# Eight-core attention and expert layers: sine as a polynomial on VectorE, one table load, row scaling on ScalarE, a weight cast on VectorE

## The chip, the cores and the metric

The kernel runs on all 8 cores of one Trainium2 chip. Each core computes 128 of the 1024 rows of the output, from its own inputs and a copy of all weights, and exchanges nothing with the others. The time is that of the slowest core, in device microseconds (us).

## The reference

```python
x = x + L0_xattn(layernorm(x), ctx_1024)          # energy = (ctx Wq + bq)(ctx Wk + bk)^T; softmax; attention applied to x's channels
x = x + L0_ffn(layernorm(x))                      # 8 experts, top 2 by softmax, silu(gate) * up, and a shared expert
x = x + L1_xattn(layernorm(x), ctx_1024, pos)     # 32 heads of 8; queries and keys turned by cos/sin of pos * freq
x = x + L1_ffn(layernorm(x))                      # 8 experts, top 2, gelu(x w1 + b1) w2 + b2, and a shared expert

def apply_axial_rope(x, pos):
    freqs = ROPE_BASE ** (-jnp.arange(half) / half)
    ang = pos[..., :, None] * freqs
    cos, sin = jnp.cos(ang), jnp.sin(ang)
    x1, x2 = (xr[..., 0], xr[..., 1])
    return jnp.stack([x1 * cos - x2 * sin, x1 * sin + x2 * cos], axis=-1)
```

x is (4, 256, 256), the context (4, 256, 128), the positions (4, 256, 2), all float32; experts have widths 176 (first layer) and 128 (second).

## The kernel before, in words

Every engine has one program, written out by hand in the order in which it runs, and the engines meet at semaphores: an instruction's `then_inc` raises one, a `wait_ge` ahead of an instruction holds everything behind it in that engine's row. `link` on VectorE makes each small instruction wait for the one before it. The numbers below are line numbers of the profile.

*Start.* VectorE makes 24 angles per row (position x frequency + phase), brings them into one turn (L1053 to L1059), ScalarE takes their sine with its own function table (L798, L800) and then loads the table with the exponential (L801). GpSimd waits for the angles before its later memsets. TensorE multiplies context by two weights (L457, L458), VectorE adds the biases (qT L1061, kT L1065), TensorE makes the energies (L463), and a softmax and two transposes give the first attention, xa (L1088).

*First feed-forward.* xn_b (L1092) is the centred and scaled xa. Weights come as float32 and are split into a float16 high and low part, high on ScalarE (L786, L794), low on GpSimd (L380, L385) or, for two pieces, on VectorE (`split0`, L1008). The hidden width of 1760 is cut into five slabs: TensorE makes gate and up values (L505), ScalarE tanh (L836), VectorE the products (`gated`, L1014; L1118), TensorE turns them (`turn0`, L520) and multiplies by the down weights (L533). Two slabs share each buffer, so the third slab of TensorE waits for the products of the first.

*Second attention.* GpSimd turns the keys by the angles once the sines and the keys are there (`rotate`, L286 to L298), TensorE transposes them (L546), the sync engine copies them into a zeroed tensor by 12 DMAs. xb (L1125) is the feed-forward's result, xn_q (L1131) its centred rows; a Newton chain of 1-column instructions (L1136, L1137) gives the inverse root. VectorE turns two parts of the queries, GpSimd the third. Eight groups of four heads follow: natural-order logits for the maximum (L608; VectorE's L1162), transposed logits (L630), exponential (ScalarE L898), values (L646). VectorE copies the results (`take_values`, L1147), TensorE turns them back (`back`, L658), VectorE divides, and Y1 plus the residual is xc (L1174).

*Second feed-forward.* Its weights are split by GpSimd in four halves, each high then low (L399, L404), from the time the queries are made on; the router's weights gate_h and gate_l by VectorE (L1163, L1166) behind the last maximum. The hidden width of 1280 is ten chunks in seven pieces (two of one chunk, three of two, two of one). For each: TensorE products, `normed` on VectorE, `gelu` on ScalarE, `weighted` on VectorE for expert pieces, a high part (ScalarE `high1`, L937; VectorE for the last two), a low part (GpSimd L423; VectorE for the last two), and `down1` on TensorE.

Where TensorE would stand idle it multiplies a constant tile (`stirred`, L432).

## Time and profile before

| what | us |
|---|---|
| median of 3 runs | 86.15 (85.08 to 86.19) |
| the profiled execution's own time | 86.38 |
| its span, slowest core (core 2) | 84.6 |
| spans of the 8 cores | 77.5 to 84.6 |
| busy on core 2: TensorE, VectorE, GpSimd, ScalarE | 67.4, 57.2, 51.8, 43.3 |

The span is from the first to the last instruction of a core; the time holds what lies around it too. All views below are of core 2 unless they name another.

### The profile page before, as it was taken

Reading aid. Unit: us, or ns where it says so; the run is one execution under the profiler, and the core shown is the slowest. Engines: PE = TensorE matmul, PEld = TensorE weight load, DVE = VectorE, ACT = ScalarE, POOL = GpSimd, SP = SyncE. Lnnn points to the kernel's source line nnn. Section 1 sums busy time; section 2 is a strip of 40 time slices with the busy share of each in tenths; the row PEclk is TensorE's granted clock in tenths of the full one; section 3 lists DMA queues with packets and bytes.
Section 4 is the critical chain, followed back from the end, with each engine's and each line's share of the span. In section 5 each row is a group of like instructions: output and inputs, shape, how many; then the busy total and the mean of one; then the engine's idle time right before and its main releaser. Section 6 shows DMA issues by size and latency. Waiting matters only on the chain.

```text
span 84.6 us, 1584 instructions; the slowest of 8 cores (77.5 to 84.6 us)
## 1 busy us (share of the span) xinstructions
PE 67.4 (80%) x542; PEld 43.9 (52%) x542; DVE 57.2 (68%) x178; ACT 43.3 (51%) x107; POOL 51.8 (61%) x62
## 2 busy tenths in 40 slices
PE   3996794999959999987286999994059988899770
PEld 1254351586627798854023676662055642798450
DVE  4498899888396522278998558889950527895760
ACT  4226891997942524194105657885005366197700
POOL 7428199999599994082899999999900000021800
PEclk9999999999999999999965579999655799999999
DMA  1979999999989888733231000000000000000001
GB/s 16 306 174 259 299 313 323 321 311 359 295 256 237 191 198 231 253 132 91 58 96 32 0 8 0 0 0 8 0 0 0 0 0 0 8 4 0 0 0 62
DMA packets 5706, 10.23 MB, mean 121 GB/s; under 512 B 601, under 2 KB 4290, under 8 KB 5698
## 3 DMA queue, kind: packets, MB, share of 16 engines
q1 hardware_dynamic: 5554, 10.09, 42.4%
q8 instruction: 4, 0.07, 0.3%
q10 hardware_dynamic: 144, 0.04, 0.3%
q14 instruction: 4, 0.03, 0.1%
HBM read 9.47 MB, written 0.13 MB: 114 GB/s over the span
## 4 chain that ended last, share of the span: by engine, by line
PE 49%; DVE 28%; issue 8%; ACT 7%; DMA 4%; POOL 1%; DVEq 0%
PE bank L505 8%; PE bank L533 7%; PE bank L646 5%; PE bank L630 5%; PE bank L608 5%; DMA tok_s<-in_tok 4%; DVE qa L1162 3%; PE bank L658 3%; DVE gate_h L1163 2%; DVE newton_q L1136 2%; PE bank L274 2%; PE bank L276 2%; PE bank L275 2%; PE bank L520 2%; PE bank L668 2%
## 5 line engine op out<-in xcount | busy, mean ns | idle before, releaser
L898 ACT ACTIVATE hid_h<-bank 128x512 f32<-128x512 f32 x16 | 9.6, 606 | 8.1 <-PE bank L630 8.1
L423 POOL TENSOR_TENSOR hid_l<-hid_l 128x256 f16<-128x256 f32 (+1 forms) x5 | 2.9, 581 | 16.2 <-ACT hid_l L937 16.2
L1162 DVE TENSOR_REDUCE qa<-bank 128x4 f16<-128x1024 f32 x8 | 9.7, 1227 | 3.2 <-PE bank L608 3.2
L399 POOL TENSOR_TENSOR w_h<-w_s,zero 128x1280 f16<-128x1280 f32 x4 | 9.4, 2353 | 3.4 <-DMA w_s<-in_w 3.4
L432 PE MATMUL bank<-stir 128*128 128x512 f16 x30 | 9.6, 429 | 1.3 <-POOL stir L364 1.3
L404 POOL TENSOR_TENSOR w_l<-w_s,w_h 128x1280 f16<-128x1280 f32 x4 | 10.4, 2610 | 0.2
L385 POOL TENSOR_TENSOR hid_l<-hid_s,hid_h 128x768 f16<-128x768 f32 (+1 forms) x6 | 9.2, 1554 | 1.3 <-ACT hid_h L786 1.3
L630 PEld LDWEIGHTS bank<-qmT,kz 128*128 128x128 f16 x64 | 5.6, 117 | 2.6 <-issue 1.0
L630 PE MATMUL bank<-qmT,kz 128*128 128x128 f16 x64 | 6.8, 255 | 0.1
L533 PE MATMUL bank<-down_s,act0T 128*128 128x256 f32 (+1 forms) x28 | 6.7, 379 | 0.0
L608 PE MATMUL bank<-kz,qT 128*128 128x512 f16 x16 | 6.2, 488 | 0.2 <-ACT qT L888 0.2
L646 PE MATMUL bank<-hid_h,va 128*32 128x128 f32 x128 | 6.1, 316 | 0.0
L786 ACT CAST hid_h<-hid_s 128x768 f16<-128x768 f32 (+1 forms) x8 | 6.0, 776 | 0.0
L658 PE MATMUL bank<-tok_s,hid_h 128*128 128x128 f32 x8 | 2.4, 396 | 4.1 <-DVE hid_h L1147 4.1
L533 PEld LDWEIGHTS bank<-down_s,act0T 128*128 128x128 f32 (+1 forms) x28 | 5.0, 190 | 0.5
L432 PEld LDWEIGHTS bank<-stir 128*128 128x128 f16 x30 | 3.1, 106 | 3.9 <-POOL stir L364 1.3
L380 POOL TENSOR_TENSOR hid_l<-hid_s,hid_h 128x384 f16<-128x384 f32 x4 | 3.6, 912 | 2.2 <-ACT hid_h L794 2.2
L836 ACT ACTIVATE half<-bank,half_factor 128x384 f32<-128x384 f32 (+1 forms) x5 | 2.8, 560 | 3.8 <-PE bank L505 3.7
L505 PE MATMUL bank<-hid_h,xnT_h_b 128*128 128x384 f16 (+1 forms) x20 | 4.6, 312 | 0.1
L1014 DVE SCALAR_TENSOR_TENSOR both<-half,bank 128x384 f32<-128x384 f32 (+1 forms) x5 | 2.6, 516 | 3.1 <-ACT half L836 3.1
L505 PE MATMUL bank<-hid_h,xnT_l_b 128*128 128x384 f16 (+1 forms) x20 | 4.7, 314 | 0.0
L505 PE MATMUL bank<-hid_l,xnT_h_b 128*128 128x384 f16 (+1 forms) x20 | 4.6, 312 | 0.0
(238 smaller groups left out, 173.1 us busy)
## 6 DMA issues: line engine op xcount, KB each, us to landing
hid_s<-in_hid SPq DMA_DIRECT2D x4, 768.0 KB, 10.3
w_s<-in_w SPq DMA_DIRECT2D x2, 1280.0 KB, 18.7
down_s<-in_down SPq DMA_DIRECT2D x1, 896.0 KB, 17.2
down_s<-in_down SPq DMA_DIRECT2D x1, 768.0 KB, 16.3
att_s<-in_att SPq DMA_DIRECT2D x1, 517.0 KB, 12.1
hid_s<-in_hid SPq DMA_DIRECT2D x1, 448.0 KB, 14.6
ctx_s<-in_ctx SPq DMA_DIRECT2D x1, 257.0 KB, 3.3
att_s<-in_att SPq DMA_DIRECT2D x1, 256.0 KB, 11.4
```

What stands on the lines that cost most here:

```text
L385: g.tensor_tensor(hid0_l[:, part], hid0_s[:, part], hid0_h[:, part], ALU.subtract).then_inc(hid0_low[s], 1)
L399: g.tensor_tensor(high, src, zero[:].to_broadcast(list(src.shape)), ALU.add).then_inc(w_high, 1)
L404: g.tensor_tensor(rest_of, src, high, ALU.subtract).then_inc(low, 1)
L432: mm(bank[:, k, 0:512], stir[:, 0:P], stir[:], start=True, stop=True)
L505: last = mm(place, rows["b"][:, c * P:(c + 1) * P], part, start=(kind == 0 and c == 0), stop=(kind == len(kinds) - 1 and c == DC - 1))
L533: last = mm(Y0, act0T[0:m, c], down0_s[0:m, c], start=(c == 0), stop=(c == NC0 - 1))
L608: last = mm(natural_place(g)[:, 2 * k:2 * k + 2], qT1[:, g], kz[:, 2 * k:2 * k + 2, g], start=True, stop=True)
L630: last = mm(logits_place(i)[:, j, t], kz[:, 2 * k + j, g, t * P:(t + 1) * P], qmT[:, g], start=True, stop=True)
L646: last = mm(place[r, at:at + P], va[:, t, HG * g + j], wT[:, (2 * g + j // 2) % WRING, j % 2, t], start=(t == 0), stop=(t == KT - 1))
L786: copy(hid0_h[:, piece0(s, k)], hid0_s[:, piece0(s, k)]).then_inc(hid0_high[s], 1)
L898: act(wT[:, i % WRING].rearrange("p j t q -> p (j t q)"), logits_place(i).rearrange("p j t q -> p (j t q)"), ACT.Exp, scale=SCALE).then_in ...
L1162: v.tensor_reduce(qa[:, HG * g:HG * (g + 1), MAXROW], natural_place(g), X, ALU.max, negate=True).then_inc(nmax_ready, 1)
```

## The change

1. *Sine.* The reduction to one turn and the sine leave the start. A polynomial of degree 13, `sines`, runs on VectorE between the two low parts it makes in the first feed-forward; its intermediate values lie in PSUM. ScalarE loads one table less, and GpSimd no longer waits for the angles.
2. *Start.* ScalarE adds the key's bias.
3. *Rows.* VectorE makes only -mean x rstd (`less_b`), ScalarE scales and shifts the rows xn_b; its first cast of slab 1 goes behind the transposes' high copies, the second behind their row copies.
4. *First feed-forward.* The low part (3, 1) moves behind slab 1's products.
5. *Second attention.* GpSimd splits the router's weights, then waits for xn_q before the first weight half. VectorE casts the last half of w2 between its two copies of results.
6. *Second feed-forward.* High parts 2, 3 and 6 are made by VectorE, 0, 1, 4 and 5 by ScalarE; all low parts but the last by GpSimd; TensorE turns the rows of weights ahead of piece 5.
7. *Stirring.* 5 for 4 ahead of xn_b's transposes, 3 for 1 ahead of xn_q's, 4 for 3 ahead of the first queries, 3 new ahead of the first maximum's transpose.

```diff
@@ GpSimd
-            pool.wait_ge(ang_ready, 1)
...
+            pool.wait_ge(tok_loaded, 16)
+            g.tensor_tensor(gate_h[:], gate_w[1], zero[:].unsqueeze(2).to_broadcast([P, DC, E]), ALU.add).then_inc(gate_split, 1)
+            pool.wait_ge(gate_split, 1)
+            g.tensor_tensor(gate_l[:], gate_w[1], gate_h[:], ALU.subtract).then_inc(gate_split, 1)
+            pool.wait_ge(xn_ready["q"], 1)
             high_part(0)
...
             for n in range(1, len(splits)):
-                high_part(n)
+                if n < len(splits) - 1:
+                    high_part(n)
                 low_part(n)
@@ ScalarE
-            act(spare[:, 1:2], spare[:, 0:1], ACT.Sin)
-            sc.wait_ge(ang_ready, 1)
-            act(trig[:], ang[:], ACT.Sin).then_inc(trig_ready, 1)
             act(spare[:, 2:3], spare[:, 0:1], ACT.Exp)
+            sc.wait_ge(qk0_psum, 2)
+            act(kT0[:], K0, ACT.Identity, bias=bk).then_inc(k0_ready, 1)
...
+            sc.wait_ge(less_b_ready, 1)
+            act(xn["b"][:], xa[:], ACT.Identity, scale=rstd["a"][:, 0:1], bias=less_b[:]).then_inc(xn_ready["b"], 1)
+
+            turn_high("b")
             split0(1, 0)
-
-            turn_high("b")
+            turn_rows("b")
             split0(1, 1)
-            turn_rows("b")
@@ VectorE
+            def sines():
+
+                link(v.tensor_scalar(TURNS, ang[:], 1.0 / (TWO_PI_HI + TWO_PI_LO), ROUND, ALU.mult, ALU.add))
+                link(v.tensor_scalar(TURNS, TURNS, -ROUND, None, ALU.add))
+                for part in (TWO_PI_HI, TWO_PI_LO):
+                    link(v.scalar_tensor_tensor(ang[:], TURNS, -part, ang[:], ALU.mult, ALU.add))
+                link(v.tensor_scalar(ANG, ang[:], 1.0, None, ALU.mult))
+                link(v.tensor_tensor(SQUARE, ANG, ang[:], ALU.mult))
+                link(v.tensor_scalar(series[:], SQUARE, SINE[-1], None, ALU.mult))
+                for term in reversed(SINE[1:-1]):
+                    link(v.scalar_tensor_tensor(series[:], series[:], term, SQUARE, ALU.add, ALU.mult))
+                v.scalar_tensor_tensor(trig[:], series[:], SINE[0], ANG, ALU.add, ALU.mult).then_inc(trig_ready, 1)
...
-            link(v.tensor_scalar(less_b[:], sum_b[:], -1.0 / D, None, ALU.mult))
-            v.tensor_scalar(xn["b"][:], xa[:], less_b[:, 0:1], rstd["a"][:, 0:1], ALU.add, ALU.mult).then_inc(xn_ready["b"], 1)
+            v.tensor_scalar(less_b[:], sum_b[:], -1.0 / D, rstd["a"][:, 0:1], ALU.mult, ALU.mult).then_inc(less_b_ready, 1)
...
-                if s == 0:
+                if s == 1:
                     split0(3, 1)
-                if s == 1:
+                    sines()
                     split0(4, 1)
...
-            v.tensor_copy(gate_h[:], gate_w[1]).then_inc(gate_split, 1)
-            link(v.tensor_tensor(eps_c[:], rstd["q"][:], rstd["q"][:], ALU.mult))
-            dve.wait_ge(gate_split, 1)
-            v.tensor_tensor(gate_l[:], gate_w[1], gate_h[:], ALU.subtract).then_inc(gate_split, 1)
-            link(v.tensor_scalar(eps_c[:], eps_c[:], -0.5 * EPS, None, ALU.mult))
-            for piece in range(len(PIECES) - 1):
-                take_values(piece)
+            link(v.tensor_scalar(eps_c[:], rstd["q"][:], rstd["q"][:, 0:1], -0.5 * EPS, ALU.mult, ALU.mult))
+            take_values(0)
+            dve.wait_ge(w2_loaded, 16)
+            v.tensor_copy(w2_h[:, NC1 // 2:].rearrange("p c n -> p (c n)"),
+                          w2_s[:, NC1 // 2:].rearrange("p c n -> p (c n)")).then_inc(last_high, 1)
+            take_values(1)
...
             weighted(2)
+            high1(2)
             normed(5)
             weighted(3)
+            high1(3)
+            normed(6)
             weighted(4)
-            normed(6)
             weighted(5)
-            split1(5)
             weighted(6)
-            split1(6)
+            high1(6)
+            low1(6)
```

The order of VectorE in the first feed-forward before, from behind slab 0's products to slab 2's (both and act are a slab's gate and product, hid_l a low part of weights, the operands in PSUM are called bank):

```order
L1008 TENSOR_TENSOR hid_l<-hid_s,hid_h 128x768
L1014 SCALAR_TENSOR_TENSOR both<-half,bank 128x384
L1118 SCALAR_TENSOR_TENSOR act<-both,comb,bank 128x144
L1118 SCALAR_TENSOR_TENSOR act<-both,comb,bank 128x176
L1118 SCALAR_TENSOR_TENSOR act<-both,comb,bank 128x64
L1008 TENSOR_TENSOR hid_l<-hid_s,hid_h 128x448
L1014 SCALAR_TENSOR_TENSOR both<-half,bank 128x384
L1118 SCALAR_TENSOR_TENSOR act<-both,comb,bank 128x112
L1118 SCALAR_TENSOR_TENSOR act<-both,comb,bank 128x176
L1118 SCALAR_TENSOR_TENSOR act<-both,comb,bank 128x96
```

and with the change, from the last product of slab 1 on:

```order
L1136 SCALAR_TENSOR_TENSOR act<-both,comb,bank 128x64
L1021 TENSOR_TENSOR hid_l<-hid_s,hid_h 128x768
L1061 TENSOR_SCALAR bank<-ang 128x24
L1062 TENSOR_SCALAR bank<-bank 128x24
L1064 SCALAR_TENSOR_TENSOR ang<-bank,ang 128x24 x2
L1065 TENSOR_SCALAR bank<-ang 128x24
L1066 TENSOR_TENSOR bank<-bank,ang 128x24
L1067 TENSOR_SCALAR series<-bank 128x24
L1069 SCALAR_TENSOR_TENSOR series<-series,bank 128x24 x5
L1070 SCALAR_TENSOR_TENSOR trig<-series,bank 128x24
L1021 TENSOR_TENSOR hid_l<-hid_s,hid_h 128x448
L1027 SCALAR_TENSOR_TENSOR both<-half,bank 128x384
```

Slab 1's products (the first row is their last) now stand ahead of the first low part. Behind it come the thirteen instructions of the sine, the second low part and slab 2's products.

GpSimd before, from the last rows of the key rotation (ka) to the third part of the queries (qa); w_h is the high part of a weight half:

```order
L295 TENSOR_TENSOR turned<-turn_sin,turn_cos 128x32x4
L297 CAST ka<-turned 128x32x8
L298 TENSOR_TENSOR ka<-turned,ka 128x32x8
L399 TENSOR_TENSOR w_h<-w_s,zero 128x1280
L286 TENSOR_TENSOR turn_cos<-hid_l,trig 128x128
L286 TENSOR_TENSOR turn_sin<-hid_l,trig 128x128
L294 TENSOR_TENSOR qa<-turn_cos,turn_sin 128x16x4
L295 TENSOR_TENSOR qa<-turn_sin,turn_cos 128x16x4
L294 TENSOR_TENSOR turned<-turn_cos,turn_sin 128x16x4
```

and with the change:

```order
L299 TENSOR_TENSOR turned<-turn_sin,turn_cos 128x32x4
L301 CAST ka<-turned 128x32x8
L302 TENSOR_TENSOR ka<-turned,ka 128x32x8
L414 TENSOR_TENSOR gate_h<-tok_s,zero 128x16
L416 TENSOR_TENSOR gate_l<-tok_s,gate_h 128x16
L402 TENSOR_TENSOR w_h<-w_s,zero 128x1280
L290 TENSOR_TENSOR turn_cos<-hid_l,trig 128x128
L290 TENSOR_TENSOR turn_sin<-hid_l,trig 128x128
L298 TENSOR_TENSOR qa<-turn_cos,turn_sin 128x16x4
L299 TENSOR_TENSOR qa<-turn_sin,turn_cos 128x16x4
```

The two parts of the router's weights stand between the keys and the first weight half.

VectorE before, behind the rotation of the queries (the eight maxima, then the router's weights, then the two copies of results, called hid_h):

```order
L1162 TENSOR_REDUCE qa<-bank 128x4 x8
L1163 CAST gate_h<-tok_s 128x16
L1164 TENSOR_TENSOR eps_c<-rstd_q 128x1
L1166 TENSOR_TENSOR gate_l<-tok_s,gate_h 128x16
L1167 TENSOR_SCALAR eps_c<-eps_c 128x1
L1147 COPY hid_h<-bank 128x512
L1147 COPY hid_h<-bank 128x256
```

and with the change:

```order
L1180 TENSOR_REDUCE qa<-bank 128x4 x8
L1181 TENSOR_SCALAR eps_c<-rstd_q 128x1
L1165 COPY hid_h<-bank 128x512
L1184 CAST w_h<-w_s 128x1280
L1165 COPY hid_h<-bank 128x256
L1173 RECIPROCAL orec<-bank 128x16
```

The two router rows have left, one cast of half of w2 has come between the two copies.

## Rows read from the trace of the kernel before

**Rows 1.** Cores: span in us and mean granted TensorE clock.
```profile
core 1: 77.5 us, clock 1.000
core 2: 84.6 us, clock 0.919
...
core 5: 82.7 us, clock 0.955
```

**Rows 2.** Windows, core 2: length, busy us (instructions) by engine, granted clock, DMA share, GB/s.
```profile
44.00:46.00 2.00, 1.25 (x9) 0.80 (x9) 2.00 (x2) 0.69 (x3) 2.00 (x1) 0.50 0.23 58
62.00:64.00 2.00, 1.74 (x18) 1.47 (x22) 0.54 (x2) 0.59 (x2) 0.00 (x0) 0.50 0.00 0
```

**Rows 3.** Timeline, core 2, attention's end: start, us, engine line operation [idle before <-releaser].
```profile
55.58 1.23 DVE L1162 TENSOR_REDUCE qa<-bank 128x4 f16<-128x1024 f32 x1 [0.38 <-PE bank L608]
...
56.38 2.32 POOL L399 TENSOR_TENSOR w_h<-w_s,zero 128x1280 f16<-128x1280 f32 x1
...
56.72 2.01 DVE L1163 CAST gate_h<-tok_s 128x16 f16<-128x16 f32 x1
...
57.52 0.65 PE L646 MATMUL bank<-hid_h,va 128*32 128x128 f32 x16
...
58.78 2.60 POOL L404 TENSOR_TENSOR w_l<-w_s,w_h 128x1280 f16<-128x1280 f32 x1
58.84 2.58 DVE L1166 TENSOR_TENSOR gate_l<-tok_s,gate_h 128x16 f16<-128x16 f32 x1
...
62.26 0.69 PE L658 MATMUL bank<-tok_s,hid_h 128*128 128x128 f32 x2 [4.10 <-DVE hid_h L1147]
...
69.44 0.42 DVE L1174 SCALAR_TENSOR_TENSOR xc<-bank,xb_bout 128x256 f32<-128x256 f32 x1 [1.55 <-PE bank L668]
```

**Rows 4.** Timeline, core 1, the same place.
```profile
56.90 0.44 PE L658 MATMUL bank<-tok_s,hid_h 128*128 128x128 f32 x2 [2.30 <-DVE hid_h L1147]
...
62.37 0.42 DVE L1174 SCALAR_TENSOR_TENSOR xc<-bank,xb_bout 128x256 f32<-128x256 f32 x1 [1.55 <-PE bank L668]
```

**Rows 5.** Timeline, core 2, TensorE at the start.
```profile
5.07 0.69 PE L458 MATMUL bank<-ctx_s 128*128 128x256 f32 x2
...
7.09 1.10 PE L463 MATMUL bank<-kT,qT 128*128 128x256 f32 x4 [0.89 <-DVE kT L1065]
```

**Rows 6.** Timeline, core 2, the scaled rows, and ScalarE's square.
```profile
11.32 2.65 POOL L380 TENSOR_TENSOR hid_l<-hid_s,hid_h 128x384 f16<-128x384 f32 x3 [0.16 <-ACT hid_h L794]
...
13.13 0.99 DVE L1092 TENSOR_SCALAR xn_b<-xa,less_b,rstd_a 128x256 f32<-128x256 f32 x1
...
36.16 0.51 ACT L876 ACTIVATE hid_l<-xb,less_q 128x256 f32<-128x256 f32 x1
```

**Rows 7.** Timeline, core 2, a 24-column instruction and the first feed-forward.
```profile
4.66 0.18 DVE L1055 TENSOR_SCALAR turns<-ang 128x24 f32<-128x24 f32 x1
...
22.46 0.96 DVE L1008 TENSOR_TENSOR hid_l<-hid_s,hid_h 128x768 f16<-128x768 f32 x1 [1.49 <-ACT hid_h L786]
...
24.34 0.62 POOL L286 TENSOR_TENSOR turn_cos<-k_s,trig 128x256 f32<-128x256 f32 x1
...
24.84 0.55 PE L520 MATMUL bank<-tok_s,act 128*128 128x128 f32 x3 [1.04 <-DVE act L1118]
...
28.47 0.49 PE L520 MATMUL bank<-tok_s,act 128*128 128x128 f32 x3
...
32.11 0.67 POOL L298 TENSOR_TENSOR ka<-turned,ka 128x256 f16<-128x256 f32 x1
...
35.25 1.06 PE L546 MATMUL bank<-ident,ka 128*128 128x128 f16 x16
```

**Rows 8.** Timeline, core 2, the first weight half and the Newton chain.
```profile
36.17 2.47 POOL L399 TENSOR_TENSOR w_h<-w_s,zero 128x1280 f16<-128x1280 f32 x1 [3.38 <-DMA w_s<-in_w]
...
37.35 1.30 DVE L1136 SCALAR_TENSOR_TENSOR newton_q<-rstd_q,nhalf_q 128x1 f32<-128x1 f32 x1
```

**Rows 9.** Timeline, core 2, GpSimd's last low parts.
```profile
79.07 1.34 POOL L423 TENSOR_TENSOR hid_l<-hid_l 128x256 f16<-128x256 f32 x2 [0.22 <-ACT hid_l L937]
```

More of the change, by code:

```diff
@@ L138, in xattn_moe_kernel @@
         act0T = sb("act0T", P, NC0, P)
-        ang, turns, trig = (sb(n, P, 3 * HD) for n in ("ang", "turns", "trig"))
+        ang, series, trig = (sb(n, P, 3 * HD) for n in ("ang", "series", "trig"))
         k_s = sb("k_s", P, KT, D)
@@ L221, in xattn_moe_kernel @@
         GATE_F0 = bank[:, 4, 0:E]
+        TURNS, ANG, SQUARE = (bank[:, 7, (i + 1) * 32:(i + 1) * 32 + 3 * HD] for i in range(3))
         K1, V1 = (bank[:, k].rearrange("p (t d) -> p t d", t=KT) for k in (5, 6))
@@ L416, in _ @@
             for n in range(1, len(splits)):
-                high_part(n)
+                if n < len(splits) - 1:
+                    high_part(n)
                 low_part(n)
-            for n, piece in enumerate(PIECES1[:LATE]):
-                pool.wait_ge(act1T_high, n + 1)
-                g.tensor_tensor(act1T_l[:, piece], act1T[:, piece], act1T_h[:, piece], ALU.subtract).then_inc(act1T_low, 1)
+            for n, piece in enumerate(PIECES1):
+                if n in LOW_BY_DVE1:
+                    continue
+                pool.wait_ge(act1T_high[n], 1)
+                g.tensor_tensor(act1T_l[:, piece], act1T[:, piece], act1T_h[:, piece], ALU.subtract).then_inc(act1T_low[n], 1)
         @block.tensor
@@ L936, in high1 @@
                 sc.wait_ge(act1T_ready, n + 1)
-                copy(act1T_h[:, piece], act1T[:, piece]).then_inc(act1T_high, 1)
+                copy(act1T_h[:, piece], act1T[:, piece]).then_inc(act1T_high[n], 1)
             sc.wait_ge(ntop_ready[1], 1)
```

60 lines of the change are left out of this document (29 added, 31 removed).

## The prediction

> **What bounds the kernel now.** I read the cores first. The time is that of the slowest core, core 2 with 84.6 us, and core 1 does the same work in 77.5 us at full TensorE clock [rows 1]. The reader is to see that seven microseconds lie between cores with one program, and that the granted clock goes with them. Next the windows: core 2 runs at 0.50, TensorE's 1.2 GHz level, around 45 us and again around 63 us [rows 2]. Then the timeline where TensorE idles longest, at the end of the attention [rows 3]. VectorE ends its last maximum at 55.58 + 1.23 = 56.8. Then come two tiny instructions of 16 columns, the two halves of the gate's weights: the cast takes 2.01 us and ends at 58.73, where GpSimd's w_h ends (56.38 + 2.32 = 58.70), and the subtraction takes 2.58 us and ends at 61.42, where GpSimd's w_l ends (61.38). So both were held by GpSimd's work on the weights. Behind them in VectorE's row stands the copy of the attention's results. TensorE ends its values at 57.52 + 0.65 = 58.2 and stands 4.10 us, until 62.26, and after it runs at half clock. Core 1 has the same stall, 2.30 us, at full clock [rows 4]. From the first transpose to xc core 2 needs 69.44 - 62.26 = 7.2 us, core 1 62.37 - 56.90 = 5.5 us.
>
> The other stages are chains: start, normalisation, feed-forward with TensorE nearly full, rotations, eight maxima, experts. All terms below are for core 2's profiled execution, then carried to the time.
>
> **Start.** Removed: five of seven 24-column angle instructions ahead of the query copy, one Sin, one table load; the key copy goes to ScalarE. The keys' matmul ends at 5.07 + 0.69 = 5.76, and the energies start at 7.09, after waiting 0.89 us on that copy [rows 5]. ScalarE adding a bias over 256 columns out of PSUM isn't in the trace; its square over 256 columns, with a bias too, took 0.51 [rows 6]. With a hop between engines that gives energies at 6.3, **-0.8** (bounds -0.5 and -1.0). GpSimd's wait on the angles goes as well; its memsets are early either way.
>
> **Normalised rows on ScalarE.** The scaling took 0.99 us on VectorE and ended just behind GpSimd's low parts, which ran from 11.32 for 2.65 us [rows 6]. ScalarE takes about 0.51 (the square) plus a hop: **-0.4** (bounds 0 and -0.6). But ScalarE's first 768-column cast of weights, which filled idle time ahead of it, now stands behind the transposes. I put that at what the scaling wins, so that the first slab's products end as late as before, seen from the stage's start, and this -0.4 is spent again there.
>
> **Sine in the feed-forward.** Thirteen instructions of 24 columns are added, each waiting for the last. The nearest row took 0.18 [rows 7], with 0.03 between: 13 x 0.21 = 2.7 us (bounds 2.0 and 3.5: operands in PSUM). The first low part that VectorE makes, 0.96 us after 1.49 us of waiting for ScalarE's cast [rows 7], now stands behind slab 1's products, not ahead. These ended at 24.8, when TensorE turned them after a stall of 1.04 [rows 7]; I take them 2.0 of the possible 2.4 us earlier, and the stall goes. But then VectorE has low part, sine, low part and slab 2's products in a row. Seen from the stage's start: products of slab 1 done 22.8, low part 0.96, 23.8; sine 2.7, 26.5; smaller low part 0.8, 27.3; slab 2's products 1.4, as slab 1's from 23.4 to 24.8: 28.7. TensorE turned slab 2 at 28.47 before [rows 7] and could now do so a microsecond earlier: a new wait of about 1.3 us. So slab 2 is 0.3 to 0.4 late against a start that is 0.8 early: **0.4 is left** at the end of the feed-forward. GpSimd's key rotation, behind the sine, ran from 24.34 to 32.78, 8.4 us [rows 7]; now it starts at 26.5 - 0.8 = 25.7 and ends at 34.1, and TensorE turned the keys at 35.25: just hidden. With 3.5 us for the sine it takes all that slack.
>
> **GpSimd's first weight half behind the query rows.** On core 2 this half waited for its transfer until 36.17, ran 2.47 us, and held the first Newton step of 1 column for 1.30 us, until 38.65 [rows 8]. The transfer doesn't come earlier by this change. Rows for the queries will be ready at about 36.1, so w_h starts at about the same moment, and the Newton chain waits for the same end: the 0.4 is **absorbed, 0** (bounds: -0.4, and +1.4 where a core's Newton chain was free and now meets the whole instruction). The stirring matmuls (5 for 4, 3 for 1, 4 for 3, 3 new) fill waits, at the last place possibly late: **+0.2** (0 to +0.6). The first stretch at half clock I leave as it is (0; down to -1.5).
>
> **Gate split to GpSimd.** It is done before w_h, where GpSimd waited 3.38 us for the transfer [rows 8] and still waits over 1 us. VectorE then copies the results right behind the last maximum. That took 62.26 - 61.42 = 0.84 us until TensorE went on: 56.8 + 0.2 + 0.84 = 57.9, and TensorE, done at 58.2, doesn't wait: **-4.1** (bounds -2.3, core 1's stall, and -4.5). Without that idle stretch the clock should stay at 2.4 GHz: 7.2 becomes 5.5, **-1.7** (bounds 0 and -1.7). In its place VectorE casts 1280 columns of w2. No row has it: by VectorE's 768-column subtraction, 0.96 [rows 7], it is 1.6 at most, by the 24-column row 0.2 at least; GpSimd's took 2.32 [rows 3]. I take 1.0. Behind it in VectorE's row stands the second copy, which TensorE asks for only after turning half the results and making the last values, most of the 5.5 us to xc. GpSimd's preceding low part ends at 56.38 [rows 3], before the cast: **0** (bounds 0 and +1.0).
>
> The Trainium skill, "SBUF — State Buffer", section "SBUF: two separate sides", says that VectorE and GpSimd share one port pair under an exclusive lock for a whole instruction, taken by VectorE work with two SBUF inputs or in a two-port mode. By this rule the two gate instructions had to wait, and the trace agrees (58.73 against 58.70). It speaks against the change too: the cast and the Newton step are of the same kinds. The Trainium skill, "VectorE: DVE Perf Modes", section "The TRN2 errata — SBUF-src ops pay a fixed extra latency per instruction", gives 58 cycles and half a cycle a column for such a cast, 0.73 us at 0.96 GHz as an estimate; the sum wouldn't change by it.
>
> **Experts.** The rows of weights are turned one piece earlier; VectorE makes the high parts of pieces 2 and 3 itself, so ScalarE goes on with its gelus. TensorE waited at the end for GpSimd's low parts, two in 1.34 us [rows 9]. These start earlier, but ScalarE now makes the high parts of pieces 4 and 5 last. No row prices the order; I take some two thirds of one low part, **-0.4** (bounds -0.9 and +0.3).
>
> **Sum.** 84.6 + 0 + 0.2 - 4.1 - 1.7 + 0 - 0.4 = 78.6 us on core 2. Core 5, 82.7 [rows 1], loses at least core 1's 2.3 and the 0.4, so it is at 80.0 at most, and with its own clock loss near 78; core 1 gains only about 2. So the eight draw together and 78.6 stands for the slowest. The profiled execution took 86.38 for a span of 84.6, 1.8 more: 80.4. The median of the runs is 86.15, 0.2 below the profiled one: **80.2 us**.
>
> **The rivals.**
> *The lock changes its victim.* The Newton chain meets w_h on every core (+1.4), and the cast waits for a whole low part, 2.6 us, and takes 1.6, so that the second copy comes 1.2 late: 80.2 + 2.6 = 82.8. For it: the 1.30 of the Newton step, and the gate rows. Against it: core 2, which sets the time, has the Newton wait already, and GpSimd's row has a gap where the cast falls. The Trainium skill's page "SBUF — State Buffer", same section, is the rule behind it. Chance 0.10.
> *The clock falls elsewhere.* Core 2 ran at half clock around 45 us behind idle time in the rotations, which stays. If some core also loses it after the attention, or the new wait of 1.4 us in the feed-forward starts such a stretch, 1.7 to 4.5 us come back: 82 to 84.7, middle 83.3. For it: eight cores, and the slowest counts. Against: the long idle stretch is gone and more stirring is in. Chance 0.14.
> *Everything stays won.* The 0.4 isn't absorbed, the first half-clock stretch goes too (-1.5): 78.3. For it: core 1 did the work in 77.5 with its stall. Chance 0.11.
> *Slower.* The 1.4 us wait at slab 2's turn, with GpSimd's late keys, drops the clock inside the feed-forward and it stays down through it. TensorE is full there, so each microsecond at half clock costs one: 8 us give 88.2. It decides from 6 us on. Against it: a wait of 1.04 us at the same place left the clock alone [rows 7]. Chance 0.05.
> *The change doesn't do what it says*: the thirteen instructions could wait for GpSimd's low parts too, a microsecond or more at a time as the scaling did [rows 6]. Each has an operand in PSUM, as the slabs' products have; this lies within the first rival.
>
> **Numbers.** Forecast 0.60 (own range 79.0 to 82.0). The range 78.0 to 83.8 takes in the first and third rival and two thirds of the second. About 2% is what a measurement of this kernel can tell from no change, 84.4 to 87.9. Faster: 0.60 + 0.10 + 0.11 + 0.09 of the clock rival = 0.90; within: 0.05 + 0.01 = 0.06; slower: 0.04.
>
> **What would show it.** Right: no wait of TensorE over 0.5 us before the first transpose of results; VectorE's copy within 0.5 us of the last maximum; clock 1.00 from there to the end; the Newton step still held until w_h ends; a wait of 1 to 2 us at the turn of slab 2; energies 0.8 earlier. Wrong: xb over a microsecond earlier (the sine is cheaper), rotations earlier than 39.5 on core 2's like, or the cast over 2 us. The forecast falls if a half-clock stretch of over 5 us stands behind the attention on the slowest core.

## The result, and the profile after

The changed kernel takes 80.7 us (median of 4 runs, 80.11 to 81.11), the kernel before 85.8 (85.08 to 86.19): a ratio of 0.94, 95% interval 0.929 to 0.951. A ratio with an interval is taken from the executions in the faster of the chip's two states, so it need not be the quotient of the medians. The forecast was 80.2. The profiled execution took 80.71 for a span of 78.9, again 1.8 us more.

The cores of the changed kernel, as in [rows 1]:

```profile
core: us from the first to the last instruction, mean granted TensorE clock
...
core 1: 78.6 us, clock 0.978
core 2: 76.3 us, clock 1.000
core 3: 78.9 us, clock 1.000
...
core 5: 77.7 us, clock 0.975
```

Core 2 fell from 84.6 to 76.3, though 78.6 was forecast for it. Core 3 sets the end, and it fell behind in the first 10 us. Core 2's way, read as differences between marks of VectorE's timeline (y is the last sum): start to xb 35.45 before, 35.35 after; xb to the start of the query rotation 4.33, 4.56; to the first maximum 4.14, 3.50; to the end of the last maximum 12.89, 11.42; to xc 12.63, 6.76; xc to y 12.54, 12.14. The six differences sum to -8.3 us, and -5.9 of it is the attention's end.

That end, against [rows 3]: VectorE and TensorE of core 2.

```profile
53.60 1.23 DVE L1180 TENSOR_REDUCE qa<-bank 128x4 f16<-128x1024 f32 x1 [0.38 <-PE bank L622]
54.75 0.20 DVE L1181 TENSOR_SCALAR eps_c<-rstd_q 128x1 f32<-128x1 f32 x1
54.99 0.69 DVE L1165 COPY hid_h<-bank 128x512 f32<-128x512 f32 x1
55.59 1.70 DVE L1184 CAST w_h<-w_s 128x1280 f16<-128x1280 f32 x1
57.21 0.41 DVE L1165 COPY hid_h<-bank 128x256 f32<-128x256 f32 x1
...
55.54 0.64 PE L660 MATMUL bank<-hid_h,va 128*32 128x128 f32 x16
56.12 0.44 PE L672 MATMUL bank<-tok_s,hid_h 128*128 128x128 f32 x2
...
58.53 0.44 PE L672 MATMUL bank<-tok_s,hid_h 128*128 128x128 f32 x2
```

The copy starts 0.16 us behind the last maximum, and TensorE goes from values to the first transpose without a bracket, where it stood 4.10. The cast of w2 is held too (1.70 here, 0.81 or 0.82 on the four cores where GpSimd is free), but nobody waits for the copy behind it: TensorE asks for it at 58.53.

The Newton chain, against [rows 8], on VectorE and GpSimd of core 2, and TensorE behind it:

```profile
37.07 0.15 DVE L999 TENSOR_SCALAR rstd_q<-guess_q 128x1 int32<-128x1 int32 x1
37.25 1.52 DVE L1154 SCALAR_TENSOR_TENSOR newton_q<-rstd_q,nhalf_q 128x1 f32<-128x1 f32 x1
38.81 0.16 DVE L1155 SCALAR_TENSOR_TENSOR rstd_q<-newton_q,rstd_q 128x1 f32<-128x1 f32 x1
39.00 0.22 DVE L1154 SCALAR_TENSOR_TENSOR newton_q<-rstd_q,nhalf_q 128x1 f32<-128x1 f32 x1
...
36.44 2.32 POOL L402 TENSOR_TENSOR w_h<-w_s,zero 128x1280 f16<-128x1280 f32 x1 [1.16 <-DVE xn_q L1149]
...
41.88 0.29 PE L604 MATMUL bank<-ident,qa 128*128 128x128 f16 x2 [1.92 <-DVE qa L302]
```

The wait for xn_q now sends w_h against the Newton chain on all eight cores: the first step takes 1.51 or 1.52 everywhere, and xb to rotation is 4.55 or 4.56. Before, w_h held that step on cores 0 and 2 alone. On cores 1, 3, 4, 5 and 6, where w_h started earlier seen from xb, it held xn_q itself (1.13 to 2.12 us for 0.35), which the new wait rules out; only core 7 was free of both. So one hold was exchanged for another: xb to rotation had been 3.81, 3.91, 3.61 and 3.26 on cores 1, 3, 5 and 7, and 4.33 to 4.90 on the other four. Core 4 of the kernel before, GpSimd and VectorE:

```profile
35.51 2.32 POOL L399 TENSOR_TENSOR w_h<-w_s,zero 128x1280 f16<-128x1280 f32 x1 [2.95 <-DMA w_s<-in_w]
...
35.85 2.12 DVE L1131 TENSOR_SCALAR xn_q<-xb,less_q 128x256 f32<-128x256 f32 x1
```

From the rotation's start to the first maximum the cores of the changed kernel take 3.50 to 4.14 us. VectorE's and GpSimd's rotations run at the same time there, and rows of both wait for each other. VectorE's last one takes 0.79 on five cores (0.21 on core 6); on core 1 it ends with GpSimd's sum:

```profile
43.71 0.72 POOL L425 TENSOR_TENSOR xb_bout<-xb,bout_s 128x256 f32<-128x256 f32 x1
...
43.72 0.79 DVE L302 TENSOR_TENSOR qa<-turned,qa 128x64 f16<-128x64 f32 x1
```

On four cores (1, 4, 5, 7) TensorE falls to 0.50 behind its idle 1.9 us; the other four stood as long and stayed at 1.00. Core 5 by windows of 2 us, against [rows 2]:

```profile
40.00:42.00 2.00, 0.15 (x3) 0.15 (x3) 1.93 (x10) 0.37 (x1) 1.47 (x5) 1.00 0.21 56
42.00:44.00 2.00, 1.75 (x7) 0.33 (x5) 1.93 (x7) 0.37 (x1) 1.94 (x6) 0.79 0.40 99
44.00:46.00 2.00, 1.85 (x10) 0.98 (x10) 2.00 (x3) 0.40 (x2) 2.00 (x2) 0.50 0.14 38
46.00:48.00 2.00, 1.89 (x17) 1.00 (x14) 1.38 (x2) 1.61 (x5) 2.00 (x2) 0.86 0.00 0
```

The feed-forward of core 2, against [rows 7]: VectorE, then TensorE, then GpSimd.

```profile
20.64 0.86 DVE L1136 SCALAR_TENSOR_TENSOR act<-both,comb,bank 128x144 f32<-128x144 f32 x3
21.42 2.24 DVE L1021 TENSOR_TENSOR hid_l<-hid_s,hid_h 128x768 f16<-128x768 f32 x1
23.58 0.17 DVE L1061 TENSOR_SCALAR bank<-ang 128x24 f32<-128x24 f32 x1
...
26.18 0.18 DVE L1070 SCALAR_TENSOR_TENSOR trig<-series,bank 128x24 f32<-128x24 f32 x1
...
28.31 0.55 PE L534 MATMUL bank<-tok_s,act 128*128 128x128 f32 x3 [1.64 <-DVE act L1136]
...
14.79 9.77 POOL L388 TENSOR_TENSOR hid_l<-hid_s,hid_h 128x768 f16<-128x768 f32 x6 [1.24 <-ACT hid_h L799]
26.43 0.93 POOL L290 TENSOR_TENSOR turn_cos<-k_s,trig 128x256 f32<-128x256 f32 x1 [1.88 <-DVE trig L1070]
```

The sine takes 2.78 us for 13 instructions. The low part ahead of it takes 2.24, where it took 0.96: GpSimd starts its six low parts late and runs them without a gap, and VectorE's, started at 21.42, waits for one of them to end. TensorE pays 1.64 at the turn of slab 2.

Last, core 3's start. Its context lands late, and the energies take almost twice as long as on core 2, though the granted clock reads 1.00 on both; what slows them is not shown:

```profile
4.74 1.22 PE L471 MATMUL bank<-ctx_s 128*128 128x256 f32 x2 [0.68 <-DMA ctx_s<-in_ctx]
...
7.47 2.05 PE L477 MATMUL bank<-kT,qT 128*128 128x256 f32 x4
```

On core 2 they start at 6.42 (before: 7.09) and take 1.10. Core 3 has its less_b at 14.19, the others between 12.13 and 12.80. Against core 2 it is 1.9 us behind there and 2.6 at the end; core 1, with the half clock, ends only 0.3 before it.

### The profile page after: what moved, and what is told of

Read it like the earlier page. It is cut to its first block, busy times and chain, and to the rows that moved or that the text cites. A ratio compares the mean times of both kernels' runs of the same rounds, so it can differ in the third digit from the quotient of the medians.

```text
span 78.9 us, 1608 instructions; the slowest of 8 cores (76.3 to 78.9 us)
## 1 busy us (share of the span) xinstructions
PE 66.4 (84%) x549; PEld 42.7 (54%) x549; DVE 54.8 (69%) x182; ACT 42.1 (53%) x105; POOL 50.8 (64%) x64
## 4 chain that ended last, share of the span: by engine, by line
PE 47%; DVE 31%; ACT 8%; DMA 5%; issue 4%; POOL 1%; DVEq 0%
PE bank L547 6%; PE bank L660 6%; PE bank L519 5%; PE bank L644 5%; DMA ctx_s<-in_ctx 5%; PE bank L622 4%; DVE hid_l L1021 4%; DVE newton_q L1154 3%; PE bank L477 2%; DVE act L1136 2%; PE bank L672 2%; PE bank L682 2%; PE bank L471 2%; DVE qa L1180 1%; PE bank L534 1%
## 5 line engine op out<-in xcount | busy, mean ns | idle before, releaser
L446 PE MATMUL bank<-stir 128*128 128x512 f16 x37 | 11.9, 439 | 1.3 <-POOL stir L368 1.3
L388 POOL TENSOR_TENSOR hid_l<-hid_s,hid_h 128x768 f16<-128x768 f32 (+1 forms) x6 | 9.8, 1672 | 1.5 <-ACT hid_h L799 1.5
L437 POOL TENSOR_TENSOR hid_l<-hid_l 128x128 f16<-128x128 f32 (+1 forms) x6 | 3.3, 561 | 9.9 <-ACT hid_l L951 8.6
L402 POOL TENSOR_TENSOR w_h<-w_s,zero 128x1280 f16<-128x1280 f32 x3 | 7.0, 2318 | 1.2 <-DVE xn_q L1149 1.2
L446 PEld LDWEIGHTS bank<-stir 128*128 128x128 f16 x37 | 3.9, 110 | 4.8 <-issue 1.7
L644 PE MATMUL bank<-qmT,kz 128*128 128x128 f16 x64 | 5.6, 219 | 0.2
L644 PEld LDWEIGHTS bank<-qmT,kz 128*128 128x128 f16 x64 | 4.3, 97 | 2.2 <-ACT qmT L906 0.9
L660 PE MATMUL bank<-hid_h,va 128*32 128x128 f32 x128 | 5.2, 279 | 0.0
L622 PE MATMUL bank<-kz,qT 128*128 128x512 f16 x16 | 4.7, 382 | 0.2 <-ACT qT L902 0.2
L857 ACT ACTIVATE act0T<-bank 128x384 f32<-128x384 f32 (+1 forms) x5 | 2.3, 454 | 4.4 <-PE bank L534 4.4
```

The source lines that it names most:

```text
L388: g.tensor_tensor(hid0_l[:, part], hid0_s[:, part], hid0_h[:, part], ALU.subtract).then_inc(hid0_low[s], 1)
L402: g.tensor_tensor(high, src, zero[:].to_broadcast(list(src.shape)), ALU.add).then_inc(w_high, 1)
L446: mm(bank[:, k, 0:512], stir[:, 0:P], stir[:], start=True, stop=True)
L622: last = mm(natural_place(g)[:, 2 * k:2 * k + 2], qT1[:, g], kz[:, 2 * k:2 * k + 2, g], start=True, stop=True)
L644: last = mm(logits_place(i)[:, j, t], kz[:, 2 * k + j, g, t * P:(t + 1) * P], qmT[:, g], start=True, stop=True)
L660: last = mm(place[r, at:at + P], va[:, t, HG * g + j], wT[:, (2 * g + j // 2) % WRING, j % 2, t], start=(t == 0), stop=(t == KT - 1))
```

## Experiments

Twelve kernels in four groups, each group on one chip beside the kernel before, whose medians there were 86.55, 85.8, 86.97 and 85.25. The changed kernel is in none of the groups: its 80.7 stood beside 85.8. So times are compared within a group, or as ratios to the kernel before (0.94 for the changed one); a difference of times across groups is rough, and there I go by stretches of the profile. Four stretches do the work: less_b to xb (feed-forward), xb to rotation, first to end of last maximum (11.42 at full clock), and that end to xc (6.75 at full clock with no stall).

**1. Only the gate's split moved, in the kernel before.**

```diff
-            v.tensor_copy(gate_h[:], gate_w[1]).then_inc(gate_split, 1)
             link(v.tensor_tensor(eps_c[:], rstd["q"][:], rstd["q"][:], ALU.mult))
-            dve.wait_ge(gate_split, 1)
-            v.tensor_tensor(gate_l[:], gate_w[1], gate_h[:], ALU.subtract).then_inc(gate_split, 1)
@@ GpSimd, ahead of high_part(0)
+            g.tensor_tensor(gate_h[:], gate_w[1], zero[:].unsqueeze(2).to_broadcast([P, DC, E]), ALU.add).then_inc(gate_split, 1)
+            pool.wait_ge(gate_split, 1)
+            g.tensor_tensor(gate_l[:], gate_w[1], gate_h[:], ALU.subtract).then_inc(gate_split, 1)
```

> The kernel before, with one edit: the gate's weights are split on GpSimd, behind the key rotation and ahead of w_h. My theory (the stall at the attention's end is the two gate instructions held by GpSimd, and the half clock behind it is its follower): 2.3 to 4.1 us of the stall and up to 1.7 of the clock go, so 80.2 to 82 us against about 86, TensorE waits under 0.5 us before the first transpose of results and runs at 1.00 from there to the end. Rival (the start, the sine's move and the last order of pieces carry a good part of the gain): 83 us or more here.

Measured: 82.54 us against 86.55, so -4.0; the theory's time is missed by half a us, and its second half fails: on core 2 TensorE still stands 1.39 us and runs at half clock behind it. VectorE, then GpSimd:

```profile
55.89 1.86 DVE L1167 TENSOR_TENSOR eps_c<-rstd_q 128x1 f32<-128x1 f32 x1
57.79 0.15 DVE L1168 TENSOR_SCALAR eps_c<-eps_c 128x1 f32<-128x1 f32 x1
...
55.42 2.32 POOL L399 TENSOR_TENSOR w_h<-w_s,zero 128x1280 f16<-128x1280 f32 x1
```

There was a third instruction of the held kind in that row: rstd x rstd (eps_c), one column, two inputs from SBUF. It ends with w_h (57.74). On core 1 the last maximum ends at 53.74, just before w_h does (53.82), and the same instruction takes 0.19:

```profile
53.65 0.19 DVE L1167 TENSOR_TENSOR eps_c<-rstd_q 128x1 f32<-128x1 f32 x1
```

The cores divide by it. On 0, 2, 4, 5 and 7 it takes 1.71 to 2.26 us, and maximum to xc is 8.05 to 9.52. On 1, 3 and 6 it takes 0.15 to 0.20, and that stretch is 6.75, as in the changed kernel. Only core 2 falls to half clock behind the stall. The change had rewritten eps_c as one tensor_scalar with the factor as a scalar (0.20 above), and the prediction passed over that line of the diff. The rival's 83 is not reached.

**2. The gate's split back on VectorE, in the changed kernel**, behind the last maximum and ahead of eps_c and the copy.

> The changed kernel, with the gate split put back on VectorE between the last maximum and the copy of results. Theory: the two instructions wait for GpSimd's low part and cast, TensorE stands 2 to 4 us before the first transpose, and some core falls to half clock behind it: 83.5 to 86.5 us against 80.7. Rival (the other edits have moved GpSimd's row so that the two instructions fall into a gap): within 1 us of the changed kernel.

Measured: 81.68 us against 86.55 in its group (0.944 of it; the changed kernel 0.94). The theory's 83.5 is missed, and the rival's number holds: the time can't be told from the changed kernel's. Its mechanism holds by half: on core 0 the cast waits and the subtraction does not:

```profile
55.26 1.90 DVE L1177 CAST gate_h<-tok_s 128x16 f16<-128x16 f32 x1
57.20 0.18 DVE L1179 TENSOR_TENSOR gate_l<-tok_s,gate_h 128x16 f16<-128x16 f32 x1
...
54.51 2.62 POOL L410 TENSOR_TENSOR w_l<-w_s,w_h 128x1280 f16<-128x1280 f32 x1
59.03 2.63 POOL L410 TENSOR_TENSOR w_l<-w_s,w_h 128x1280 f16<-128x1280 f32 x1 [1.90 <-DVE w_h L1183]
```

GpSimd waits from 57.13 for the w2 cast that is now VectorE's, so there is nothing to hold the second instruction. Maximum to xc is 6.75 to 9.81, 7.8 in the mean: 1.1 more than 6.75. Moving the gate alone brought 4.0, taking only it out again costs about 1 in this stretch: three parts (gate, eps_c, w2 cast) each weaken the same stall, and their prices don't add. The part of the w2 cast is read from these rows; no run takes it alone out of this stall.

**3. The Newton steps of the query norm in another form.**

```diff
             for _ in range(3):
-                link(v.scalar_tensor_tensor(newton["q"][:], rstd["q"][:], nhalf["q"][:, 0:1], rstd["q"][:], ALU.mult, ALU.mult))
-                link(v.scalar_tensor_tensor(rstd["q"][:], newton["q"][:], 1.5, rstd["q"][:], ALU.add, ALU.mult))
+                apart_step("q", rstd["q"])
```

> The changed kernel, with the three Newton steps of the query norm written as two tensor_scalar instructions each (the form of the steps of norms a and b), so that none reads two whole tensors from SBUF. Theory (an instruction with two SBUF tensors as inputs is what GpSimd's running instruction holds): the first step takes 0.27 us and not 1.52, the query rotation starts 1.0 to 1.3 us after the point it has now, seen from xb (3.4 us and not 4.55), and the time falls by about 1 us to 79.6. Rival (any short VectorE instruction behind the GpSimd one is held, whatever its form): 1.5 us again, and 80.7. Second rival (the time is given back because TensorE then waits for the zero-padded keys or for GpSimd's own rotation): hold gone, gain under 0.4.

Measured: 77.69 us against 86.55. Core 2:

```profile
37.44 0.27 DVE L1074 TENSOR_SCALAR newton_q<-rstd_q,nhalf_q 128x1 f32<-128x1 f32 x1
37.75 0.21 DVE L1075 TENSOR_SCALAR rstd_q<-newton_q,rstd_q 128x1 f32<-128x1 f32 x1
...
36.62 2.32 POOL L402 TENSOR_TENSOR w_h<-w_s,zero 128x1280 f16<-128x1280 f32 x1 [1.17 <-DVE xn_q L1149]
...
40.88 0.28 PE L604 MATMUL bank<-ident,qa 128*128 128x128 f16 x2 [0.74 <-DVE qa L302]
```

The same GpSimd instruction runs over the whole chain and holds nothing. So the form decides, and the first rival falls: the hold goes and xb to rotation is 3.59, 1.0 less. All the traces agree. Of the two-tensor form, 35 steps began with 0.6 us or more of a GpSimd weight half still to run, and each took at least 1.29 us; of the other form there were 107, and none took over 0.28. But the expected 79.6 is missed by 1.9, as two more things went that the theory left out. The rotations meet less (first maximum 3.28 us behind the rotation's start, not 3.50 to 4.14). And TensorE's idle 1.9 us became 0.74, and no core shows the half clock around the first maxima (first to end of last 11.42 on all, where four cores had 12.16 to 12.62).

**4. The sine at the start again, the key copy still on ScalarE** (angles on VectorE, `act(trig[:], ang[:], ACT.Sin)` ahead of the key copy, Exp's table after it).

> The changed kernel, with the sine made at the start as before (five angle instructions on VectorE, the function on ScalarE), while ScalarE still makes the key copy, ahead of the load of its Exp table. Theory (the thirteen instructions cost what TensorE waits at the turn of slab 2, 1.6 to 2.0 us, and the start's gain is the key copy on ScalarE alone): less_b comes 0 to 0.3 later than in the changed kernel, the wait at the turn of slab 2 falls under 0.5, xb comes 1.2 to 1.8 earlier: 79.3. Rival (the angle instructions and the table loads were what held the start, so taking the sine out of the start is what won): less_b 0.8 or more later, total 80.7 or more. Second rival (the wait at slab 2 is the low part held by GpSimd, not the sine): xb under 0.5 earlier.

Measured: 79.71 us against 86.55 (0.921; the changed kernel 0.94). less_b to xb is 21.22 against 23.07 on every core, so the sine in the feed-forward costs 1.85 us. The query copy, behind the angle instructions, starts at 6.26 or 6.27 on seven cores, where it started between 5.03 and 6.08; less_b is at 13.05 to 13.2 on six cores and 14.0 on two. Both the theory and the first rival hold a part: the start did gain 0.6 by losing the sine (median of the eight less_b, 12.6 for 13.2), and the feed-forward paid 1.85 for it. So the change's first item, taken alone, loses about 1.2 us.

**5. More stirring ahead of the queries**: `stirred(2, 10)` for `stirred(2, 4)` in the changed kernel.

> The changed kernel, with ten in place of four stirring matmuls ahead of the first turn of queries, so that TensorE's idle 1.9 us there (it stays idle 0.7 in the kernel with the other form of Newton steps) is filled, while the Newton step is still held 1.5 us. Theory (of the 3 us which that form won, 1.0 to 1.3 are the hold, and the rest is the stretch at half clock around the first maxima, which follows the idle time): granted clock 1.00 on nearly all cores, first maximum 3.3 to 3.5 us behind the start of the rotation, and 79.0 us. Rival (the stretch comes from something else, such as the load of the first logits): cores with 0.50 around 45 us as before, 80.7. Second rival (stirring at the end is late and holds the turn of queries): 0.3 us or more later on every core.

Measured: 80.52 us against 85.8, the median no different from the changed kernel's. The clock did what the theory says: 0.999 or 1.000 on all cores, first to last maximum 11.42 on all eight, where core 1 had 12.61 and core 5 12.20. So the half clock does go with the idle time, and the rival falls; it costs 0.7 to 1.2 us on the cores that have it. The rotation still starts 4.56 to 4.71 behind xb. Against the theory, the first maximum is 4.13 to 4.16 us behind its start on five cores and 3.50 on three, at full clock: that part is the two engines' rotations, not the clock. The slowest core is again one with a late start (core 5, less_b at 14.02). Three of the four runs (80.52 to 80.72) have one core that ends at 78.7 to 78.9. The fourth has none over 77.2 and took 78.98, the expected time; the changed kernel's fastest took 80.11. So the stretch is worth about 1 us where no core starts late, and the late start hides it, as far as one run can tell.

**6. The sine on GpSimd**, 22 plain instructions between memsets and low parts, with the Newton steps of 3.

> The changed kernel with the other form of the query norm's Newton steps, and with the whole sine, angles included, on GpSimd as 22 plain instructions of 24 columns between its memsets and its first low part, where it idled 4.5 us (5.46 to 10.02 on core 2). Theory (the sine costs only where it stands in VectorE's feed-forward row; on GpSimd it is hidden): query copy no later than now, wait at the turn of slab 2 under 0.5 us, xb 1.6 to 1.9 earlier seen from less_b (21.2 us and not 23.07), and 75.9 us. Rival (22 linked GpSimd instructions take over 0.25 us each, reach past 10 us and push GpSimd's low parts): they take 5.5 us or more, the first slab starts up to 1 us late, 76.5 to 77.7. Second rival (GpSimd's many short instructions hold VectorE's start): less_b over 0.5 later.

Measured: 77.46 us against 85.8, where run 3 had 77.69 on another chip; the rival is right, and the expected 75.9 is missed. An instruction of 24 columns mostly takes 0.23 to 0.28, but with the linking wait one starts every 0.33 to 0.35 us, and the chain ends at 12.9 and not at 10. The low parts are 3 us late, TensorE waits for them twice (0.41 and 0.76 on core 2), and less_b to xb is 21.9 to 23.3.

**7. Rows of norm b on VectorE again**, and ScalarE's first cast ahead of the transposes, on 3.

> The kernel with the other form of Newton steps (77.7 us), and the rows of norm b scaled on VectorE again, with ScalarE's first 768-column cast ahead of the transposes, as in the kernel before. Theory (by the prediction's terms the scaling on ScalarE won 0.4 us and the moved cast spent it): start of the transposes of xn_b 0.4 later seen from xa, and xb within 0.3 us of where it is: 77.7. Rival (the moved cast is what makes GpSimd's low parts late, so that VectorE's low part is held for 1.3 us and TensorE waits at slab 2): xb 0.5 to 1 us earlier from xa, 77.0. Second rival (the scaling by ScalarE is the whole gain of the stage): xb 0.4 to 1 later, 78.4.

Measured: 77.85 us (76.88 to 78.63), so the rival's 77.0 is not reached in the median (in the profiled execution core 6 starts late, less_b at 14.15); the trace decides. less_b to xb is 22.0 to 22.5 against 23.07, though on core 2 the transposes come 0.5 us later (1.42 behind less_b, not 0.91; 1.24 on four others). The first rival is right; VectorE, GpSimd and TensorE of core 2:

```profile
22.31 0.95 DVE L1019 TENSOR_TENSOR hid_l<-hid_s,hid_h 128x768 f16<-128x768 f32 x1
...
13.67 1.69 POOL L388 TENSOR_TENSOR hid_l<-hid_s,hid_h 128x768 f16<-128x768 f32 x1
15.52 6.45 POOL L388 TENSOR_TENSOR hid_l<-hid_s,hid_h 128x768 f16<-128x768 f32 x4 [0.16 <-ACT hid_h L799]
...
27.91 0.55 PE L534 MATMUL bank<-tok_s,act 128*128 128x128 f32 x3 [0.80 <-DVE act L1135]
```

GpSimd starts its 768-column parts 1.1 us earlier and is idle when VectorE's comes.

**8. The experts' end in the old order**, on 3.

> The kernel with the other form of Newton steps (77.7 us), and the order of the experts' end as in the kernel before: rows of weights turned behind piece 5, high parts of pieces 2 and 3 on ScalarE, both splits of the last two pieces on VectorE. Theory: xc to y takes 12.54 us and not 12.15, total 78.1. Rival (the gain of 0.4 in the changed kernel's tail came from GpSimd's or ScalarE's other timing): 12.15 still.

Measured: 79.08 us (78.09 to 79.43), 1.0 over the expected 78.1; xc to y 12.61 to 12.64 on all cores, not 12.15, as the theory says. The order is worth 0.5 us of the profile; the rest of the time's excess is not explained by it.

**9. ScalarE scales the rows, but casts first**, on 3: `split0(1, 0)` moved ahead of `sc.wait_ge(less_b_ready, 1)`.

> The kernel with the other form of Newton steps (77.7 us); ScalarE still scales the rows of norm b, but its first 768-column cast stands ahead of that instruction, in the 1.1 us that ScalarE waits there for VectorE, and not behind the first transposes. Theory (the moved cast, not the scaling, made GpSimd's row 1.1 to 1.3 us late, so that it held VectorE's low part for 1.3 us and TensorE waited 0.8 us more at slab 2): GpSimd's first 768-column low part starts at most 0.2 us behind its last 384-column one, VectorE's low part takes 0.95 us and not 2.24, the wait at the turn of slab 2 is 0.8 us or less, and xb comes 0.8 to 1.0 us earlier seen from less_b (22.1 to 22.3): 76.8. Rival (the cast is 0.1 to 0.3 too long for the gap and delays the scaling by as much as it wins): transposes 0.2 or more later, xb at most 0.4 earlier, 77.4.

Measured: 79.19 us against 86.97 (0.915, 0.904 to 0.927). The stretch does as the theory says, less_b to xb 22.2 to 22.7, but VectorE's low part is still held in part (1.62), TensorE waits 1.46 to 1.48 on seven cores and not 0.8, and the expected 76.8 is missed: run 11, on the same chip and without this edit, takes the same 79.19. On core 6 w1 lands late, w_h starts behind 38.0 and meets the query rotation: 5.4 us from its start to the first maximum and not 3.3, half clock behind it, and that core's 77.9 is the time.

**10. Sine at the start, copies exchanged**, on 9: ScalarE copies the queries, VectorE the keys behind its angles.

> The kernel with the cast first and the other form of Newton steps, with the sine of the kernel before (five angle instructions more on VectorE at the start, the function on ScalarE) and the two copies of the start exchanged: ScalarE copies the queries, as soon as they are there, VectorE the keys, behind its angle instructions. Theory (the sine at the start is free if neither copy stands behind it): less_b within 0.3 us of 12.4, xb 21.2 us or less behind less_b, 75.7 us. Rival (the angles land too late, at 4.8, so that the key copy comes at 6.3 on every core as the query copy did in the variant with the sine at the start): less_b 0.5 to 0.9 later, 76.3. Second rival (GpSimd's key rotation, no longer waiting for the sine, now meets VectorE's work and nothing is won in the feed-forward): 76.8.

Measured: 78.29 us against 86.97 (0.902, 0.892 to 0.913), 0.9 below run 9; the expected 75.7 is missed by 2.6. less_b comes at 12.98, 0.6 later than the theory has it, as the first rival says. less_b to xb is 20.5, xb at 33.5 on most cores, two us ahead of the changed kernel. But the rotation starts at 37.1, just when w1 lands. Core 7, GpSimd and VectorE:

```profile
37.37 2.32 POOL L402 TENSOR_TENSOR w_h<-w_s,zero 128x1280 f16<-128x1280 f32 x1 [4.10 <-DMA w_s<-in_w]
...
37.59 2.14 DVE L298 TENSOR_TENSOR qa<-turn_cos,turn_sin 128x32 f16<-128x32 f32 x1
```

The same instruction on core 3:

```profile
37.59 0.19 DVE L298 TENSOR_TENSOR qa<-turn_cos,turn_sin 128x32 f16<-128x32 f32 x1
```

37.37 + 2.32 = 39.69, and the held one ends at 39.73. On core 3 w1 landed at 35.0; its span is 73.3, core 7's 76.5.

**11. The last half of w2 on GpSimd again**, on 3.

> The kernel with the other form of Newton steps (77.7 us), and the second half of w2 cast on GpSimd again, so that VectorE has no cast between the two copies of results. Theory (the cast on VectorE, 2.07 us there because a GpSimd instruction holds it for 1.3, ends before TensorE asks for the second copy and costs nothing; GpSimd is free again long before the experts' pieces either way): 77.7, xc within 0.2 us of its distance from the last maximum. Rival (the held cast makes the second copy late): xc 0.3 to 0.8 us earlier, 77.2. Second rival (GpSimd's last low part now ends 1.3 us later and is waited for by the first products with w2): xc to y 0.3 or more longer.

Measured: 79.19 us against 86.97, not the expected 77.7; in the profiled execution two cores with late starts set it. Maximum to xc is 6.74 to 6.75: the held cast costs nothing. xc to y is 12.43 and not 12.15, but not as the second rival has it, since GpSimd ends at 60.5 on core 2, and TensorE's first product with w2 is at 67.8. Where the 0.28 comes from stays open.

**12. w_h behind GpSimd's own rotation**, on 10.

```diff
-            pool.wait_ge(xn_ready["q"], 1)
-            high_part(0)
             pool.wait_ge(q_ready, 1)
...
+            high_part(0)
             low_part(0)
```

> The kernel with the sine at the start and the copies exchanged (78.3 us), and GpSimd's first half of weights cast behind its own query rotation and the sum with the output bias, not behind the rows for the queries; its later work is 2.4 us later, and its last low part should end near 62 us, 6 us ahead of the first products with w2. Theory (w1 lands between 35.0 and 37.4 on different cores; where it lands late, the cast holds VectorE's query rotation by 1.3 to 2.1 us, and TensorE falls to half clock behind that): on every core the first maximum is 3.3 us behind the start of the rotation, no rotation instruction takes over 0.5, granted clock 1.00 on all cores but for a late start, spans 73.3 to 74.8, and 75.8 us. Rival (the work pushed back is then waited for: VectorE's cast of w2 is held by a whole low part, or the first piece with w2 waits for GpSimd): xc or y later by 0.5 to 1.5, 76.5 to 77.3. Second rival (the spread of the starts sets the time): 77 us with all rotations free.

Measured: 76.05 us (6 runs, 75.73 to 76.95) against 85.25 (11 runs), 0.892 of it where the changed kernel has 0.94. It is 4.6 us below that kernel's 80.7, and their ranges are 3 us apart. The first maximum is 3.3 to 3.4 us behind the rotation's start on seven cores (core 2: 3.7), clocks are 0.998 and over, spans 73.2 to 73.9:

```profile
core 1: 73.3 us, clock 1.000
core 2: 73.9 us, clock 1.000
...
core 5: 73.3 us, clock 1.000
```

## Why the prediction came out right, and where it was wrong

The time was right to half a us, and that is in part luck. The sum is written for core 2, and core 2 came out 2.3 us below it (76.3 for 78.6). The 78.9 us that decided belong to core 3, whose late start is in no term, and cores with the half clock end close behind. The large term, the stall at the attention's end, is right in size and in mechanism; around it terms erred in both directions.

- **Gate split, -4.1, and clock, -1.7**: 5.9 on core 2, and the mechanism is shown by runs 1 and 2. The attribution was incomplete: once the gate is gone, a third instruction, eps_c, is held in its place (1.86 on core 2 in run 1, and on four other cores), and the change needed its new form. Moving the gate alone gives 4.0.
- **"Absorbed, 0" for w_h behind xn_q**: the wait stayed as it was on core 2 (+0.2), and the bound of +1.4 came true on the one core that had been free (core 7: +1.3). Cores 1, 3 and 5 lost 0.65 to 0.95, as they gave up a hold of xn_q for a longer one of the Newton step. It counted, as the slowest core was no longer core 2. This is the half of the first rival, given 0.10, that happened. Run 3 prices it: 1.0 us of hold, and with the rotations and the clock behind it the largest term left in the changed kernel.
- **First half-clock stretch "as it is"**: on core 2 it went (-1.47 us, first to last maximum), which is the bound of -1.5, and cores 1, 4, 5 and 7 have one. Another 0.64 us on core 2, from the rotation's start to the first maximum, is not the clock: run 5 has both values at 1.00. That rotations of the two engines hold each other is in no term.
- **"So the eight draw together"**: to 76.3 to 78.9, not to one value. The late start of one core (1.9 us for less_b) was in no term.
- **Normalised rows, -0.4 spent again by the cast**: mis-sized. The transposes of xn_b start 0.91 us behind less_b, where they started 1.24 behind: the scaling won 0.3 (0.5 against core 2 of run 7). With both undone in run 7 xb comes 0.6 to 1.1 earlier, so the moved cast lost not 0.4 but about 1.2, because GpSimd's later, gapless row holds VectorE's low part (2.24 for 0.96).
- **Sine**: 2.78 us for 2.7; a wait of 1.64 at slab 2's turn for 1.3 to 1.4; GpSimd's keys at 34.8 for 34.1, still hidden. Two errors cancel in it: seen from less_b, slab 1's products came 2.6 us earlier (9.22 for 11.84 behind it) and not 2.0, and the low part behind them was 1.3 longer. xb won 0.1, not 0.4. What the sum hid is that the sine's move alone loses (run 4): without the sine this stage takes 21.22 from less_b to xb, with it 23.07, and 22.50 before. The reordering won 1.3 and the sine spent 1.85.
- **Start, -0.8**: energies 0.67 earlier on core 2. With the sine at the start and the key copy on ScalarE (run 4) they begin at 7.12 there, as before (7.09), so the gain is the sine's.
- **Cast of w2, 1.0 at no cost**: 0.81 to 1.70, at no cost (run 11); where nothing held it, it took 0.81 or 0.82, against the prediction's estimate of 0.73. The reading that GpSimd's low part ends before it failed on core 2: the attention ended 2 us earlier, GpSimd's row did not, and the low part (53.98 + 2.62 = 56.60) held the cast, started at 55.59. **Experts, -0.4**: -0.4 on core 2; undoing the order costs 0.5 (run 8). **Stirring, +0.2**: no run prices it.

The Trainium skill, "SBUF — State Buffer", section "SBUF: two separate sides", states the rule behind these rows: VectorE in a two-port mode, or with two inputs from SBUF against a GpSimd instruction that reads SBUF, and GpSimd exclude each other for a whole instruction. The rows shown here agree: held were the cast of 16 columns (1.90), the one-column product of two tensors (1.86, 1.52), xn_q, a tensor_scalar of 256 columns (2.12), the low part (2.24) and the rotation's tensor_tensor (2.14); not held were the same Newton step with one tensor input (0.27), the sine's first steps, with an operand in PSUM, under GpSimd's last low part (0.17 to 0.20 each), and the copies from PSUM. The prediction put the rule to the gate, the cast and the Newton step, but not to the other VectorE rows that GpSimd overlaps; eps_c and the low part were among them.

## What to carry to other kernels

Where two engines hold each other, list every instruction of the held kind in the whole stretch, not the one that shows the stall, and change its form first: two tensor_scalar for two scalar_tensor_tensor cost 0.1 us more a step, took 1.2 us of hold away (1.0 net), and 3 us of time with the rotations and the clock behind it. A long instruction that starts when a transfer lands hits whatever stands there. A wait in front of it can only choose the victim (here the Newton step for xn_q), so put it behind the critical chain and not at its first possible moment. And when the slowest core is cured, the next one sets the time: work out the terms for each core that could be it.
